# One group of 28 heads instead of groups of 16 and 12, its expert tiles behind the convolution

## The edit

The windows are one of 28 heads. The padding rows then belong to one group: `2 * 28 + 7` = 63 tiles instead of 70. The functions that lay out the slots follow from it: the window opens in slot 31 (before: 19 and 31), so two tiles are begun in slot 31 and four in each of slots 32 to 46. `ALONE` becomes 32: all heads' own products go by `turn_c`. The convolution keeps six PSUM banks up to slot 30. The turned hidden rows of a tile go to a bank of their own from tile 2 on (`LATE`, before: 38). The gathers may be five heads to a slot (before: four) and come in slots 48 to 53; the four heads through all experts begin in slot 48 (before: 34), with all eight places of a slot.

```diff
-WINDOWS = [16, 12]
+WINDOWS = [28]
@@ gathers():
-        while j < DENSE and len(some) < (1 if s <= H else 4) and done_slot(window_of_head(j)) < s:
+        while j < DENSE and len(some) < (1 if s <= H else 5) and done_slot(window_of_head(j)) < s:
@@
-GATED = H + 2
+GATED = SLOTS
```

## What the kernel has to compute

```python
# attention part: k = v = ctx, q = layernorm(x), per head of 8 channels
kv  = einsum('bhil,bhjl->bijhl', k_, v_)
y   = causal_convolution(kv, ssm_kernel)          # by FFT in the reference
out = einsum('bijhl,bhil->bjhl', y + kv * D, q_)
x   = x + out
# expert part, h = layernorm(x), 4096 rows of 512
logits  = h / norm(h) @ router_w
w, sel  = top_k(softmax(logits), 2);  w = w / sum(w)
x = x + sum over the two chosen experts e of  w_e * (h @ Wa[e] @ Wb[e])
```

## Where the time went without the edit

| what | value |
|---|---|
| median of three runs | 657.53 us (657.29 to 658.11) |
| the profiled execution | 659.95 us, its span 658.0 us |
| TensorE, VectorE, ScalarE, GpSimd busy | 97%, 76%, 51%, 31% of the span |
| VectorE busy from 160 to 260 us | 99.03 us of 100 |
| TensorE, VectorE busy from 360 to 500 us | 140.0 and 112.8 us of 140 |
| last product of the convolution on TensorE | ends at about 512 us |
| last tile's output product on TensorE | about 610 us |
| chain that ended last | TensorE 75%, VectorE 13% |

### Profiler output for the unedited kernel

The page is one execution under the profiler, slowest core; times in us unless marked ns, Lnnn a source line. Parts: engine busy times, 40 slices in busy tenths (PEclk is TensorE's granted clock), DMA queues, the critical chain, the costliest instruction groups (busy, mean ns, idle before and its releaser), DMA issues.

```text
span 658.0 us, 11026 instructions
## 1 busy us (share of the span) xinstructions
PE 636.8 (97%) x3288; PEld 486.6 (74%) x3288; DVE 498.2 (76%) x1075; ACT 336.9 (51%) x877; POOL 206.4 (31%) x189
## 2 busy tenths in 40 slices
PE   7999998999899998999999999999999899999997
PEld 6888786877778776788778887887787676766443
DVE  4999997998999999998778887778884334700175
ACT  4665554553545553656566655545445574655110
POOL 2002184055128218401700034100600077400472
PEclk7999998999999999899999999999999899999999
DMA  8455758559456445544754447334643399995696
GB/s 235 164 150 161 222 207 265 173 184 300 131 149 215 104 127 185 160 141 134 224 178 155 141 160 246 123 120 146 204 148 113 128 314 394 364 305 182 210 301 218
DMA packets 72376, 127.96 MB, mean 194 GB/s; under 512 B 7616, under 2 KB 24128, under 8 KB 72320
## 3 DMA queue, kind: packets, MB, share of 16 engines
q1 hardware_dynamic: 63168, 97.56, 47.0%
q0 software_dynamic: 8960, 29.37, 12.6%
q10 hardware_dynamic: 192, 0.34, 0.2%
HBM read 79.72 MB, written 47.53 MB: 193 GB/s over the span
## 4 chain that ended last, share of the span: by engine, by line
PE 75%; DVE 13%; issue 5%; DMA 4%; ACT 1%; POOL 0%; DVEq 0%; SPq 0%; ACTq 0%; POOLq 0%
PE y L813 26%; PE h_ps L882 10%; PE o_ps L902 9%; PE xg_ps L863 5%; PE y L954 4%; PE y L927 4%; PE m_ps L837 3%; PE o_ps L813 3%; DVE weighted L1152 3%; DMA weighted<-in_x_turned_dram 2%; PE xg_ps L813 2%; PE t_ps L787 2%; PE h_ps L813 2%; PE t_ps L824 2%; DMA c_row<-in_c_flat_dram 2%
## 5 line engine op out<-in xcount | busy, mean ns | idle before, releaser
L813 PE MATMUL y<-pair,toep 128*128 128x256 f32 (+1 forms) x904 | 238.2, 405 | 0.0
L813 PEld LDWEIGHTS y<-pair,toep 128*128 128x128 f32 x904 | 164.3, 192 | 34.5 <-issue 0.4
L512 POOL TENSOR_TENSOR rstd<-ve,minus_half 128x2 f32<-128x2 f32 (+2 forms) x26 | 26.5, 1018 | 291.9 <-DVE ve L1064 291.8
L882 PEld LDWEIGHTS h_ps<-wa,xg_turned 128*128 128x128 f32 x560 | 71.6, 193 | 29.9 <-issue 28.2
L537 POOL DMA_INDIRECT sorted_rows<-xn,slot_of x56 | 79.7, 1423 | 26.4 <-issue 14.9
L882 PE MATMUL h_ps<-wa,xg_turned 128*128 x560 | 76.7, 280 | 0.4 <-ACT xg_turned L656 0.2
L656 ACT COPY xg_turned<-xg_ps 128x512 f32<-128x512 f32 x70 | 41.2, 588 | 64.8 <-PE xg_ps L863 64.3
L902 PE MATMUL o_ps<-wb,hidden_turned 128*128 x140 | 73.1, 604 | 0.0
L1135 DVE TENSOR_TENSOR weighted<-y,qs 128x320 f32<-128x320 f32 x78 | 38.3, 491 | 42.4 <-PE y L813 41.9
L1152 DVE TENSOR_TENSOR weighted<-weighted 128x768 f32<-128x768 f32 x64 | 61.2, 956 | 10.1 <-issue 7.6
L1147 DVE TENSOR_TENSOR weighted<-weighted 128x768 f32<-128x768 f32 x64 | 61.2, 957 | 1.5 <-ACT weighted L594 1.1
(11 more groups left out here) (151 smaller groups left out, 1050.2 us busy)
## 6 DMA issues: line engine op xcount, KB each, us to landing
xg<-sorted_rows SPq DMA_DIRECT2D x70, 256.0 KB, 3.7
outputs<-yo SPq DMA_DIRECT2D x70, 256.0 KB, 3.3
c_in<-in_c_t_dram SPq DMA_DIRECT2D x32, 352.0 KB, 5.0
x<-in_x_t_dram SPq DMA_DIRECT2D x32, 256.0 KB, 5.4
weighted<-in_x_turned_dram SPq DMA_DIRECT2D x32, 256.0 KB, 3.6
out_dram<-x SPq DMA_DIRECT2D x32, 256.0 KB, 3.9
toep<-padded_taps SPq DMA_DIRECT2D x31, 256.0 KB, 4.5
sorted_rows<-xg SPq DMA_DIRECT2D x23, 256.0 KB, 6.2
```

The costliest lines, as they stand in the source:

```text
L512: nc.gpsimd.tensor_tensor(out, base, minus_half[:, 0:n], ALU.pow).then_inc(done, 1)
L813: product = pe.matmul(unit_ps[bank_of(no)][:, 0:hi - lo], toep[:, h % 2, (r - n) * P:(r - n + 1) * P], pair[:, h % 2, n, lo:hi], start=(n ...
L882: product = pe.matmul(h_ps[:, 0:RANK], xgt[:, n * P:(n + 1) * P], wa_flat[:, bass.ds(offsets[t] + n * RANK, RANK)], start=(n == 0), stop=( ...
```

## A guess before measuring

VectorE was to pace the emptied heads and TensorE to end last, the gathers just fitting: 65 us less, 68 more, net +3, plus 7.5 at the end, taken as 8 to 9 over 657.5: 666 us, range 657 to 674.

## Timing with the edit

Run time went up by 4.4%.

The changed kernel takes 685.67 us (median of four runs, 682.79 to 688.42) against 657.41 us for the kernel before: a ratio of 1.0437, 95% interval 1.0395 to 1.0478. It is 28 us slower. The profiled execution took 682.79 us with a span of 681.0 us, against a span of 658.0 us before, so the two traces show 23 us of the difference.

The account below looks back on a forecast made before the run.

Parts of the forecast that it names:

- The convolution: Heads 20 to 31, emptied of tiles, fall from 18.5 to 13.1 us each, held by VectorE; 65 us less.
- The tiles: Behind the convolution, 29 more tiles at 2.35 us of TensorE each cost 68 us.
- TensorE's sum, +3 us: Net of 65 us saved in the convolution and 68 us of added tiles, the four heads' TensorE work unchanged.
- The gathers, "at 1.0 us each": All 56 on GpSimd's queue beside the last four heads take 56 to 58 us, just fitting beside about 61 us.
- The end: After TensorE ends, head 31's addition stands ahead of five combinations: 7.5 us of VectorE and a store, +7.5.
- The way to the other side: Emptied heads run at TensorE's 12.4 us, late gathers cost nothing beyond the old end: 655 us; chance of faster 0.13.

## Afterwards

### Why the prediction was wrong

The main cause of the measured outcome: with one group of 28 heads all 56 gathers stand behind the last tile, and GpSimd starts them 1.36 us apart, from 4 us after the last tile's product. That is 75 us, and the last one's landing, its two additions and the store are 10 more, so the stretch from the last tile to the end is 89 us where it was 48. The kernel before had 32 of its 56 gathers done beside tiles and only 24 (31 us) behind the last one, under 44 us of TensorE's work. With half of the gathers left out the kernel took 668.5 us instead of 685.7; with all 56 but half of their bytes it took 683.5, and with half of the four heads' matmuls left out 684.1. Buffers don't set the pace either: GpSimd waited 1.2 us for them.

Point by point:

- The convolution. The prediction said that heads 20 to 31 would fall from 18.5 to 13.1 us each, held there by VectorE, and that 65 us would come off. Right: from 12.8 to 13.9 us from head to head (head 30 to 31 took 16.8, the group's table being made by VectorE in that slot), VectorE busy for 139.0 of the 140 us from 260 to 400, and 68.8 us in all.
- The tiles. It said 2.35 us for each of 29 more behind the convolution, 68 us. Right: 62 tiles' output products stand in the 145.0 us between the last convolved head and the last tile, 2.34 us each. The stage grew by 50 us only, as the four heads' work left it.
- TensorE's sum, +3 us. Nearly right by itself: where half the gathers were left out TensorE finished 0.5 us after the kernel before. In the changed kernel it finished 8.3 us later: it waited 6.6 us for VectorE, which was waiting for gathers, and at a lower granted clock after that its last sixteen matmuls took 8.70 us instead of 7.03.
- The gathers, "at 1.0 us each" 56 to 58 us, "so it just fits". This is the step that failed. 1.0 us is the busy time of one instruction (0.996 us mean). The same row shows 3.4 us of idle put down to "issue", 0.3 us ahead of each of eleven gathers, and the sum left it out. In the kernel before, the last group's 24 gathers start from 615.1 to 645.6 us, 1.33 us apart; the first two and the line's last start:

```profile
615.12 0.94 POOL L553 DMA_INDIRECT qs<-outputs,out_of  x1 [46.33 <-DMA outputs<-yo]
616.36 0.95 POOL L553 DMA_INDIRECT qs<-outputs,out_of  x1 [0.30 <-issue]
...
L553 POOL DMA_INDIRECT qs<-outputs,out_of x20: 942/946/1358, 542.3 to 645.6; - x20
```

56 times that pace is 75 us and does not fit under 61 us of TensorE. So the path was wrong too: GpSimd's queue ended last, and not TensorE. At that pace the same sum would have given 4 + 75 + 10 = 89 us behind the last tile, which is the measured stretch.

- The end. It said five combinations behind head 31's addition, 7.5 us. The mechanism is real: with half of the gathers left out, where it decides, six heads' additions took 9 us there. In the changed kernel the queue hides it, as the last gather started 7.4 us after head 31's addition.
- The way to the other side (655 us, TensorE's own pace for the emptied heads and gathers for nothing) did not happen in either half.

With half of the gathers, where the queue no longer ends last, the kernel took 668.5 us, near the forecast of 666: the gathers' term was what the sum had wrong. Part of that nearness is luck, as TensorE's +3 came out smaller and the tail longer.

The 28 us can be split by the runs: with half the gathers 11 us of loss are left (668.5 against 657.2), nearly all of it the tail of six heads behind head 31; the other 17 are what the second half of the gathers adds (685.7 less 668.5). Where only the four heads were put behind all tiles, in two groups as before, the kernel took 668.5 us too, but by another way: the 33 tiles behind the convolution, part of them beside the first group's gathers, went at 2.60 us each instead of 2.35, so that taking 17 us of work out from between them brought 9. Given the large group, that placement saves: with the four heads beside the tiles again the kernel took 717.9 us (one run), its last tile 35 us later and its end too.

What stays open: how much of the 28 us a different order on VectorE (the last heads' combinations ahead of head 31's addition) would bring back. It wasn't tried; in the changed kernel the queue's end bounds it.

### What to carry to other kernels

An engine's pace through a row of like instructions is the distance between their starts, not their mean duration; the idle time printed in the same row belongs to the price, and with 56 of them 0.3 us is 17 us. When work is grouped so that a whole stage must be finished before the next may start, list what the queue of every engine has to do behind that barrier, and compare each with the longest, before counting what the grouping saves. A row of steps that waits for another engine in a fixed order passes a slow queue on to engines that have nothing to do with it.

### What the runs showed of the hardware

- GpSimd's gather of 128 rows costs its queue 0.95 us and 0.30 us of issue, 1.25 us at the least and 1.33 to 1.39 us on average, and this doesn't depend on the bytes: 256 KB and 128 KB for one gather gave 1.36 and 1.35 us. Some instructions take up to 1.47 us instead of 0.95; why, the runs don't settle, nor whether the pace depends on the number of rows.
- Landing depends on the bytes: with half of them the median from issue to landing fell from 4.9 to 3.4 us.
- With the four heads beside the tiles again, TensorE's granted clock stood at 0.50 (1.2 GHz) through the last 56 us, in which it had no instruction. In the changed kernel, after TensorE had waited 4.88 us for VectorE, the granted clock was 0.50 from 653.5 to 656 us and 1.00 (2.4 GHz) from 659 to 663, with TensorE busy throughout; the sixteen matmuls of L954 there took 8.70 us, where sixteen of the same shape (L927) just before the wait took 7.03.
